# The openings and closings of four attention stages in a two-layer decoder: another order of fills, normalisations, squares and inverses, and the second group's stack loads held until the first group's are in

### What does this kernel compute?

```python
def _L0_attn_ref(x, w_attn, w_proj):
    q, k, v = split_heads(x @ w_attn.T)
    att = jnp.einsum('bhqd,bhkd->bhqk', q, k) / jnp.sqrt(jnp.float32(D))
    att = jax.nn.softmax(jnp.where(causal, att, -jnp.inf), axis=-1)
    return merge(jnp.einsum('bhqk,bhkd->bhqd', att, v)) @ w_proj.T
...
    q, k = _rmsnorm(q, q_norm_w), _rmsnorm(k, k_norm_w)      # _L1_attn_ref, not causal
...
    x = x + _L0_attn_ref(_layernorm(x, axis=-1), ...)
    x = x + _L0_xattn_ref(ctx_1024, ctx_1024, _layernorm(x, axis=-1), ...)
    x = x + _L0_ffn_ref(_layernorm(x, axis=-1), ...)
    x = x + _L1_attn_ref(_layernorm(x, axis=-1), ...)
    x = x + _L1_xattn_ref(_layernorm(x, axis=-1), ctx_1024, ctx_1024, mask_BxSxS2_ff0, ...)
    x = x + _L1_ffn_ref(_layernorm(x, axis=-1), ...)
```

### What was edited?

In both self attentions GpSimd fills the ones rows of the key stack after the third parts instead of ahead of them, and the loads of the second group's stack wait until all 12 of the first group have landed (192 = 12 x 16). The causal one fills its other constants first and scales the weights after the first inverse deviation; the other one takes its squares, scales and leftovers in an interleaved order. The second batch is normalised earlier, the last inverse of sums later, and filler matmuls are added or taken away. In both cross attentions the third batch is normalised ahead of the maxima; in the first of them the router's constants are built inside the loop, and VectorE's wait for them moves to batch 2. The last hunk, cut here, makes the same edit of `idle` in the first cross attention.

```diff
--- before.py
+++ after.py
@@ -303,6 +303,7 @@
 
                 store(0, 0)
                 stack(0, 0, both=False)
+                sp.wait_ge(stacked[0], 192)
                 stack(0, 1, both=False)
                 store(0, 1)
                 stack(0, 2)
@@ -383,20 +384,21 @@
                     inverse_deviation(0)
                     pool.wait_ge(gains_loaded, 32)
                     pool.tensor_scalar(gains[:, 0:1], gains[:, 0:1], HD ** -0.5, None, ALU.mult).then_inc(scaled, 1)
+                    inverse_deviation(1)
+                    pool.memset(values[:, :, :, :, HD:], 1.0).then_inc(ones_ready, 1)
                 else:
+                    pool.memset(values[:, :, :, :, HD:], 1.0).then_inc(ones_ready, 1)
+                    pool.memset(later[:, 0:S - P], 0.0).then_inc(later_ready, 1)
+                    pool.tensor_copy(later[:, S - P:S], c.causal_qk[:]).then_inc(later_ready, 1)
+                    inverse_deviation(0)
                     pool.wait_ge(qk_loaded, 16)
                     pool.tensor_scalar(wqk[:, :, 0:D], wqk[:, :, 0:D], HD ** -0.5, None, ALU.mult).then_inc(scaled, 1)
-                    inverse_deviation(0)
-                inverse_deviation(1)
-                pool.memset(values[:, :, :, :, HD:], 1.0).then_inc(ones_ready, 1)
-                pool.wait_ge(ones_ready, 1)
+                    inverse_deviation(1)
+                for i in ITEMS:
+                    third_part(0, i)
+                pool.wait_ge(part2_cut, 4)
                 pool.memset(k_stack[SHIFT:KROWS], 1.0).then_inc(ones_ready, 1)
                 pool.wait_ge(ones_ready, 2)
-                if causal:
-                    pool.memset(later[:, 0:S - P], 0.0).then_inc(later_ready, 1)
-                    pool.tensor_copy(later[:, S - P:S], c.causal_qk[:]).then_inc(later_ready, 1)
-                for i in ITEMS:
-                    third_part(0, i)
                 cut_shift(0)
                 if norm:
                     pool.wait_ge(bias_loaded, 16)
@@ -530,7 +532,7 @@
                             transposed(b + 2, 1)
                         if (g, j) in ((3, 1), (3, 3)) and next2:
                             projected(b + 2, j // 2)
-                        if (g, j) == (3, 0):
+                        if (g, j) == ((3, 0) if more else (3, 2)):
                             inverted(b, 0)
                         if (g, j) == (0, 0) and more and norm and b >= 0:
                             mean_square(b + 1, 0)
@@ -566,6 +568,8 @@
 
                 def stack_keys(g):
                     act.wait_ge(parts_stored[0], 32)
+                    if g == 1:
+                        act.wait_ge(stacked[0], 192)
                     for r, part in enumerate(K_PART):
                         act.dma_start(k_stack[HD * r:HD * r + HD, GH * g:GH * g + GH, :],
                                       scratch[1, 64 * g:64 * g + 64, part, :].rearrange("(h d) t -> d h t", d=HD)).then_inc(stacked[g], 16)
@@ -590,9 +594,9 @@
                     stack_keys(0)
                     second_part(0, 2)
                     second_part(0, 3)
-                    stack_keys(1)
                     transposed(1, 0)
                     transposed(1, 1)
+                    stack_keys(1)
                 else:
                     for i in ITEMS:
                         projected(0, i)
@@ -705,10 +709,10 @@
 
                     n, more, next2 = 4 * b + g, b + 1 < B, b + 2 < B
                     if half == 0:
+                        if j == 2 and n == N - 1:
+                            divide(n - 1)
                         if (g, j) == (3, 2):
                             normalise(b, 0)
-                        if j == 2 and n == N - 1:
-                            divide(n - 1)
                         if (g, j) == (1, 3) and more:
                             valued(b + 1, 0)
                         if (g, j) == (2, 0) and more:
@@ -751,20 +755,25 @@
                 layer_norm(0, range(TT))
                 statistics(1, range(TT))
                 aggregate(1)
+                layer_norm(1, range(TT))
                 if norm:
-                    for half in range(2):
-                        for i in (2 * half, 2 * half + 1):
-                            opening_square(i)
-                        for i in (2 * half, 2 * half + 1):
-                            opening_scale(i)
-                        for i in (2 * half, 2 * half + 1):
-                            leftover(0, i)
+                    opening_square(0)
+                    opening_square(1)
+                    opening_scale(0)
+                    opening_scale(1)
+                    opening_square(2)
+                    leftover(0, 0)
+                    opening_square(3)
+                    leftover(0, 1)
+                    opening_scale(2)
+                    opening_scale(3)
+                    leftover(0, 2)
+                    leftover(0, 3)
                 else:
                     for i in ITEMS:
                         leftover(0, i)
                 valued(0, 0)
                 valued(0, 1)
-                layer_norm(1, range(TT))
                 if causal:
                     dve.wait_ge(later_ready, 2)
                 for i in range(16):
@@ -895,7 +904,7 @@
                     last.then_inc(pv_done, 1)
 
                 start_of_mt = opening.index(("mt", 0))
-                spin(pe, c, out_ps, 20)
+                spin(pe, c, out_ps, 20 if norm else 27)
                 for use in opening[:start_of_mt]:
                     if use[0] == "s":
                         spin(pe, c, out_ps, 4)
@@ -928,6 +937,8 @@
                             side_work(*use)
                 with_values(N - 1, TT - 1)
                 for use in closing:
+                    if use[0] in ("ot", "ob"):
+                        spin(pe, c, score_ps[:, 0], 4)
                     side_work(*use)
 
     nc.clear_and_free_semaphores(made)
@@ -1266,14 +1277,12 @@
                 statistics(1)
                 layer_norm(1)
                 statistics(2)
+                layer_norm(2)
                 dve.wait_ge(ready, 1)
                 dve.wait_ge(rest_loaded, 16 * 4)
                 valued(0)
-                maxima(0, 0)
-                maxima(0, 1)
-                layer_norm(2)
-                maxima(0, 2)
-                maxima(0, 3)
+                for n in range(4):
+                    maxima(0, n)
                 for b in range(B):
                     more, next3 = b + 1 < B, b + 3 < B
                     if more:
@@ -1405,7 +1414,7 @@
                 WORK = {"xt": turn, "k": keys, "q": queries, "v": value_rows, "ot": turn_out, "ob": turn_back, "e": output,
                         "S": scores, "M": maxima, "PV": with_values}
 
-                idle = {("xt", 0, 0): (out_ps[:, 0], 20), ("M", 0, 0): (out_ps[:, 0], 4), ("M", 0, 2): (out_ps[:, 0], 4)}
+                idle = {("xt", 0, 0): (out_ps[:, 0], 20), ("M", 0, 0): (out_ps[:, 0], 4)}
                 for step in steps:
                     if step in idle:
                         spin(pe, c, *idle[step])
@@ -1644,13 +1653,6 @@
                 add_bias(0)
                 spread_keys(2)
                 add_bias(1)
-                pool.iota(column[:], pattern=[[1, P]], base=0, channel_multiplier=0, allow_small_or_imprecise_dtypes=True).then_inc(router_ready, 1)
-                pool.memset(before[:], 1.0).then_inc(router_ready, 1)
-                pool.memset(counts[:], 0.0).then_inc(router_ready, 1)
-                pool.wait_ge(router_ready, 3)
-
-                pool.affine_select(out=before[:], in_=before[:], compare_op=ALU.is_gt, fill=0.0, base=0,
-                                   pattern=[[-1, P]], channel_multiplier=1).then_inc(router_ready, 1)
                 for b in range(B):
                     if b >= 2:
                         add_normed(b - 2)
@@ -1664,6 +1666,14 @@
                         shift(b + 1, 1)
                     if b + 3 < B:
                         inverse_deviation(b + 3)
+                    if b == 0:
+                        pool.iota(column[:], pattern=[[1, P]], base=0, channel_multiplier=0, allow_small_or_imprecise_dtypes=True).then_inc(router_ready, 1)
+                        pool.memset(before[:], 1.0).then_inc(router_ready, 1)
+                        pool.memset(counts[:], 0.0).then_inc(router_ready, 1)
+                        pool.wait_ge(router_ready, 3)
+
+                        pool.affine_select(out=before[:], in_=before[:], compare_op=ALU.is_gt, fill=0.0, base=0,
+                                           pattern=[[-1, P]], channel_multiplier=1).then_inc(router_ready, 1)
                     if b == 3:
                         pool.wait_ge(depths_loaded, 16 * len(router.loads()))
                         pool.tensor_scalar(router.wqkv[:, :, 0:D], router.wqkv[:, :, 0:D], HD ** -0.5, None, ALU.mult).then_inc(depths_scaled, 1)
@@ -1866,18 +1876,17 @@
                 statistics(1)
                 layer_norm(1)
```

(13 more changed lines are left out.)

### What does the profiler show before the change?

How to read it: one execution, slowest core, us unless ns; L and a number is a source line. 1 busy time by engine, 2 the same in 40 slices (tenths; PEclk the granted TensorE clock), 3 DMA queues, 4 the chain that set the end, 5 groups by cost and what they waited for, 6 DMA issues and landing times. The chain is left out here.

```text
span 2460.5 us, 43406 instructions
## 1 busy us (share of the span) xinstructions
PE 2217.1 (90%) x13480; PEld 1390.6 (57%) x13481; DVE 1407.9 (57%) x3651; ACT 1184.3 (48%) x2803; POOL 823.4 (33%) x976
## 2 busy tenths in 40 slices
PE   7899998788986799899999999889985899999998
PEld 5344443354645566533333333345553799999997
DVE  4676776335864443577777777366655534343443
ACT  1666666523542563277777777523323433333332
POOL 3333333244432321333332321055431433333333
PEclk8999999899998899999999999999998999999999
DMA  6344434113220410323333333100009122222221
GB/s 163 105 134 130 137 126 129 48 48 129 90 80 34 114 42 1 97 82 99 105 104 95 104 100 100 56 10 10 9 19 381 51 34 36 34 36 34 36 34 23
DMA packets 160820, 196.94 MB, mean 80 GB/s; under 512 B 27238, under 2 KB 121104, under 8 KB 160528
## 3 DMA queue, kind: packets, MB, share of 16 engines
q1 hardware_dynamic: 145008, 175.47, 22.6%
q0 software_dynamic: 13680, 17.84, 4.4%
q10 hardware_dynamic: 1968, 1.60, 0.5%
HBM read 124.83 MB, written 70.12 MB: 79 GB/s over the span
## 5 line engine op out<-in xcount | busy, mean ns | idle before, releaser
L510 ACT ACTIVATE self_probs<-self_score_ps 128x512 f32<-128x512 f32 (+3 forms) x1024 | 472.3, 516 | 245.8 <-PE self_score_ps L878 240.9
L678 DVE TENSOR_REDUCE self_neg_max<-self_max_ps 128x1 f32<-128x512 f32 x512 | 328.2, 684 | 121.6 <-PE self_max_ps L867 117.8
L867 PE MATMUL self_max_ps<-self_k_stack,self_q_stack 96*128 96x512 bf16 (+3 forms) x1024 | 344.1, 343 | 42.1 <-DVE self_neg_max L675 30.6
L878 PE MATMUL self_score_ps<-self_q_stack,self_k_stack 99*128 99x512 bf16 (+3 forms) x1024 | 337.3, 344 | 14.6 <-ACT self_probs L510 13.3
L2784 ACT ACTIVATE x_stream<-experts_up_ps,experts_bias_now 128x128 f32<-128x128 f32 x568 | 161.9, 368 | 351.9 <-PE experts_up_ps L2996 351.9
L675 DVE CUSTOM_DVE_ANT_0 self_masked<-self_max_ps,self_later 128x256 f32<-128x256 f32 (+3 forms) x512 | 229.2, 487 | 120.8 <-PE self_max_ps L867 98.6
L2996 PEld LDWEIGHTS experts_up_ps<-experts_tileT,x_stream 128*128 128x128 f32 x2272 | 267.4, 194 | 5.2 <-issue 1.6
L2996 PE MATMUL experts_up_ps<-experts_tileT,x_stream 128*128 128x128 f32 x2272 | 267.8, 277 | 1.3 <-DVE x_stream L2906 1.3
L3006 PE MATMUL experts_down_ps<-experts_down,x_stream 128*128 x1136 | 256.8, 379 | 0.0
L893 PE MATMUL self_out_ps<-self_probs,self_values 128*32 128x512 f32 (+3 forms) x2048 | 234.3, 530 | 12.6 <-POOL self_probs L366 6.5
L878 PEld LDWEIGHTS self_score_ps<-self_q_stack,self_k_stack 99*128 99x128 bf16 x1024 | 98.2, 98 | 253.9 <-ACT self_probs L510 184.5
(11 more groups left out here) (338 smaller groups left out, 3730.4 us busy)
## 6 DMA issues: line engine op xcount, KB each, us to landing
self_parts_dram<-self_parts SPq DMA_DIRECT2D x64, 384.0 KB, 2.7
self_q_stack<-self_parts_dram SPq DMA_DIRECT2D x384, 64.0 KB, 2.3
self_k_stack<-self_parts_dram SPq DMA_DIRECT2D x360, 64.0 KB, 2.3
self_out_dram<-self_o_raw SPq DMA_DIRECT2D x60, 256.0 KB, 2.1
crossx_out_dram<-crossx_o_raw SPq DMA_DIRECT2D x16, 512.0 KB, 2.7
experts_up<-moe_up_dram SPq DMA_DIRECT2D x8, 1024.0 KB, 9.2
experts_down<-moe_down_dram SPq DMA_DIRECT2D x8, 1024.0 KB, 10.5
self_o_now<-self_out_dram SPq DMA_DIRECT2D x30, 256.0 KB
```

The costliest lines, as they stand in the source:

```text
L510: act.activation(probs[:, GH * ((4 * n + j) % PROBS) + h, 0:w], score_ps[:, (16 * n + i) % 3, 0:w], ACT.Exp).then_inc(exp_done, 1)
L678: dve.tensor_reduce(neg_max[:, n % 2, t, h:h + 1], max_ps[:, i % 2, 0:w], AX, ALU.max, negate=True).then_inc(max_read, 1)
L867: last = pe.matmul(max_ps[:, i % 2, 0:w], q_stack[0:ROWS, h, P * t:P * t + P], k_stack[0:ROWS, h, 0:w], start=True, stop=True)
L878: last = pe.matmul(score_ps[:, m % 3, 0:w], k_stack[0:KROWS, head, P * j:P * j + P], q_stack[0:KROWS, head, S - w:S], start=True, stop=True)
```

### How fast was the old version?

| | us |
|---|---|
| median of 3 runs | 2475.18 |
| lowest to highest | 2461.34 to 2475.93 |
| span of the profiled execution | 2460.5 |
| PE busy | 2217.1 (90%) |
| DVE busy | 1407.9 (57%) |
| ACT busy | 1184.3 (48%) |
| POOL busy | 823.4 (33%) |

### What did the forecast say?

Openings and closes overlap little and steady loops pace later work, so earlier starts should move whole stages: 8 + 6 + 7.5 + 6 + 1.5 = 29 us off 2475.18, giving 2446 us, 8 times in 10 between 2431 and 2461.

### What happened to the run time?

Change in run time: -1.6%.

| | us |
|---|---|
| before, median of 4 runs | 2475.47 (2461.34 to 2475.93) |
| after, median of 4 runs | 2433.77 (2427.04 to 2436.62) |
| ratio after to before | 0.9843, 95% interval 0.9822 to 0.9863 |
| span of the profiled execution after | 2433.2 |

The kernel became faster by 1.6%, 39 us (34 to 44 by the interval); the two medians alone differ by 41.7 us. The two profiled executions differ by 27.3 us only (2460.5 and 2433.2): launches of one kernel scatter, and the profiled launch of before was near the lowest of its runs. Which part of a difference is the change's had to be read from several launches; the experiments give six more traces.

The account below looks back on a forecast made before the run.

Parts of the forecast that it names:

- Cross attentions: Openings of both cross attentions: 7.5 us in the first, from normalisation and router's constants, and 6 us in the second.
- the third normalisation: Cross attentions: moved into an idle stretch, it saves 2.5 us in the first (rest hidden behind matmuls), 6 in the second.
- The moved router's constants: First cross attention: VectorE idled 9.40 us for GpSimd to build them; without that wait some 5 us come back.
- First self attention, opening: Moving the fill brings the first store some 3 us earlier; with the hold and longer warm-up, 8 us in all.
- 1 to 3 for the clock: First self attention's opening: the longer warm-up of 27 fillers may keep the clock up for the projections, 1 to 3 us.
- The hold: Both self attentions' openings: holding back the second group's loads should give 2 to 3 us in each.
- Second self attention, opening: Earlier squares bring the key stack's issue forward about 3 us and the hold adds 2 to 3: 6 us.
- the squares: Second self attention: the last two took 3.22 us beside GpSimd; taken earlier they bring the key stack's issue forward about 3 us.
- Closes: Stage closes, with fillers at a falling clock and a later inverse: 1 to 2 us, entered as 1.5 in the sum.
- The strongest way to lose: Self attentions: in-order waits delay the second group's maxima and the fill ends late before the first shift; about 2485 us.

### Why was the prediction right?

The prediction was 2446 us and faster, by a sum of 29 us from openings and closes; the time is 2434 us, 39 us (34 to 44) less. Sign and cause were right, the sum was a quarter too small, and several of its terms were mis-sized: some errors cancelled, which is luck.

**The main cause.** In four openings an engine did work that nobody waited for yet ahead of, or between, the work that the first tiles waited for. With the order changed, the openings are shorter by 4 to 8 us each, two closes by 2 to 3 us, and the loops behind them pass it on. With the cross attentions' part alone the kernel took 2450.6 us (ratio to before 0.9922), with the self attentions' part alone 2449.0 us (0.9916), with both 2433.8 us (0.9843): each half carries half, and they add up.

**Cross attentions: 7.5 and 6 us predicted; 8.3 and 7.7 measured.** The step was that the third normalisation stands between two pairs of maxima, runs 4.52 and 6.15 us beside GpSimd, and can move into a stretch where VectorE is idle. It moved there and took 1.38 us. With it alone put back in both, the ratio was 0.9889 instead of 0.9843, 11 us of the 39 (4 to 19 by the two intervals), and the second cross attention again spent 20.5 us instead of 13.1 from its first maxima to its first exponential: of what was run alone this is the largest single cause.

The division in the first cross attention was off, and its sum came near by luck. The normalisation gave 5.8 us there, not 2.5: the stretch from first maxima to the loop's end is 223.3 us after, 229.1 with it put back. The rest was not hidden behind the matmuls, as the step had it: TensorE waited 4.03 us for it, the clock fell to 1.2 GHz, and four matmuls of the query projection behind took 3.78 us instead of 1.98. The moved router's constants, with the fillers taken out, gave about 2.4 us, not 5, and that is uncertain: the stretch was 231.5 before as the mean of three launches, which lie from 229.9 to 233.3. The wait of 9.40 us for them was really gone. But with the normalisation alone put back VectorE still waited 5.70 us for TensorE at the same place, so that the maximum behind it came 3.7 us earlier from the stage's start than with the whole cross part put back (36.2 and 39.9), and the next one only 2.1 (40.2 and 42.3).

The Trainium skill, on the page "SBUF — State Buffer", section "Who interferes with whom", says that a VectorE operation in a mode with two ports and GpSimd shut each other out for a whole instruction ("the other fully blocks (not throttle)"), and that reductions are not touched. This case's trace does not show the mode, but its times agree: the four operations took 1.38 us alone and 6.16 beside GpSimd's 5.84 us of work, while the reductions of the maxima took 1.22 us with GpSimd busy or not.

**First self attention, opening: 8 us predicted; 6.8 measured, between 3 and 9 by launch.** Three launches with the change and the hold reached the first exponential at 49.2, 49.8 and 55.6 us, three without at 57.8 to 58.8. That the fill of 6.92 us held back the store was right: in a launch of the unchanged kernel whose projections ran at full clock (7.23 us instead of 9.41), the store left no earlier (27.82 and 27.88). After the change it left at 23.78 at the lower clock and at 20.95 to 21.14 at the higher, so 4.1 and about 6.8 us earlier, where the step counted 3, and 1 to 3 for the clock. The hold (the second group's loads wait until the first group's have landed) was counted at 2 to 3 us and gave 0.9: 8.3 us from the first load to the first tile without it, 7.4 with it (mean of four launches).

What the step missed is that two things are not steady. The clock: it stayed up ahead of the projections in four of five launches with the longer fillers, and in one of three without, too few to say what the longer fillers are worth; in the profiled launch of after they were over 2.0 us before the transposes, and the clock stood at 1.2 GHz. And the landing of the store, from the end of its second issue to the first loads, which takes 2.0 us in some launches and about 4 in others. Sending the other loads of x later did not cure that (3.9 us with nothing else under way); in all three slow ones a 16 KB packet of instructions, 0.9 to 1.9 us long, starts within the store, whose last packets leave only when it has ended. The weights' scaling, which GpSimd now does beside the first normalisation and not ahead of it, also lengthened that from 1.38 to 2.07 us, which I had left out.

**Second self attention, opening: 6 us predicted; 4.2 measured.** The key loads were issued 4.6 us earlier (28.9 and 24.3 us from the stage's start), more than the 3 predicted from the squares. The hold was the mis-sized term: counted at 2 to 3 us ahead of the first maximum, it gave about 1 there (without it that tile starts at 33.5 instead of 32.4 us), since the first 12 loads still took 8.2 us with it, 8.6 before. And 1.0 us was given back behind it: TensorE now waits 2.66 us for the loads, and in the profiled launch of after the first four maxima ran 0.61 to 0.63 us instead of 0.38. In the run without the hold that loss was 2 us, so at the first exponential the hold is worth 2.2.

**Closes: 1 to 2 us predicted; 4.5 measured.** 14.2 us (mean of three launches) became 11.5 in the first self attention (mean of five), 13.1 became 11.3 in the second. I had set the fillers' own time against the clock that they keep, and taken the balance as nearly even. It is not: the 16 matmuls of the output projection took 5.84 and 5.26 us before, partly at 1.2 GHz, and 3.69 after, at 2.4 GHz throughout. In this pair of launches that makes 3.7 of the 4.5 us; the fillers were not run without the later inverse.

**The rest.** These parts make 31.5 us. The loops of the self attentions were 2.5 and 3.4 us shorter by the means of the launches with and without the change, for which the prediction had no term. The ranges overlap in both (415.5 to 421.5 and 413.1 to 420.0; 521.5 to 527.8 and 520.0 to 522.5). The later inverse belongs there (before, TensorE waited 1.97 us for ScalarE just behind it), but was not run alone; whether the rest is real stays open.

**The strongest way to lose** was that ScalarE and SyncE, now waiting in order for the first stack, would hold up the second group, and that the late fill would delay the first shift, at about 2485 us, a figure with no sum behind it. Neither happened: in the first self attention the fill ended at 36.4, ten us ahead of the first shift's cut at 46.7, in the second at 1015.3, ahead of 1022.0.

### What carries over to other kernels?

Ahead of a loop, an operation that nobody waits for yet belongs into the stretch where its engine is idle, not between two that others wait for. Beside another engine's work it can last about as long as that work and not its own length: 6.16 us here beside 5.84 of GpSimd, 1.38 alone. Count an idle row only as far as the loop behind it has no slack. And a difference of 1 or 2% between two single traces should be read stage by stage over several launches, since one pair here showed 27 us of 39.

### What did the runs show of the hardware?

Filler matmuls of a fixed number do not fill a fixed time: the same 54 lasted 7.60 us in one launch and 8.13 to 8.81 in four others. The quicker ones had come to full pace sooner (20 of them between 8 and 10 us, 12 to 18 in the others) and left the longer gap behind them, 2.0 us against 0.7 to 1.2, and there the clock fell. The same holds for the three launches with 40 fillers: in the two where they lasted 6.3 us the clock fell, in the one with 7.4 it stayed. The gap alone does not decide, as that one left 2.35 us of it. The Trainium skill, on the page "TensorE: Matmul & The Clock Gate", section "What's actually happening", says that the clock follows how busy the engine has recently been; the granted clock of 0.50 behind the gap of 2.0 us and 1.00 behind that of 1.1 agrees, that of 1.00 behind 2.35 us shows that a single gap is not the whole of it.

A wait of TensorE costs more than its length when the clock falls with it: 4.03 us of waiting for one normalisation were followed by four matmuls in 3.78 us, which take 1.98 at the higher clock.

The first loads from the parts' store (2 x 384 KB) could start 2.0 us behind the end of its second issue in five of eight launches, and 3.9 to 4.4 us behind it in the others, in one of them with no other load sent. In those three a 16 KB packet of instructions started within the store, and the store's last 8 packets left only behind it; in the five it started after the store's last packet.
